# A graph attention edge loop: GpSimd copies the next set's source columns in the middle of the present set's gathers

## Chip, cores and metric

The kernel runs on one core of one Trainium2 chip. The metric is the device time of one execution in microseconds (us); lower is better. The median of three runs of the kernel before is 3767.73 us.

## The reference

A graph attention layer on 6250 nodes with 256 features and 200000 edges, followed by a mixture of 8 expert networks, each with a residual. The part that matters here, cut short:

```python
proj = (x @ Wp.T).reshape(-1, H, FO)                 # H = 8 heads of FO = 32
s = leaky_relu(scores_src[src] + scores_trg[trg])    # one score a head and edge
exp_s = exp(s - max(s))
denom = segment_sum(exp_s, trg)
out = segment_sum(proj[src] * (exp_s / denom[trg]), trg) + x @ Wskip.T
```

`src` is random, `trg` (the edges' `dst`) is sorted. So each edge needs a row of `proj` from a random place, and the rows of one target node are summed.

## The kernel before

The kernel runs its stages one after the other. Edge tables are built, then the node phase computes for each node a row of 264 floats (256 of the projection and 8 source scores) and stores it in DRAM as `proj_table`. The edge phase, which the change is about, walks over all edges. After it tokens are routed, the expert networks run, and the results are combined.

In the edge phase the edges are cut into subsets of 128, one edge a partition. Four subsets are a set (`SET = 4`), eight sets a round (`ROUND = 8`), and a loop goes over 49 rounds, whose body is written out for the eight sets `u = 0..7`. There are 392 sets and 1568 gathers. Row buffers are used in turn: `BUF = 4` of them, set `u` takes `k = u % BUF`.

Each engine has its own program, and semaphores tie them together. For a set:

- GpSimd waits until the weighing of the set that used the buffer last is done (`weigh_done`), copies the set's four source columns out of `src_tab` into the small tile `idx[k]` (L614), waits for that copy (`idx_ready`), and issues four indirect DMAs (L620), each of which gathers 128 rows of `proj_table` into `rows[k]`.
- VectorE compares target numbers (`onehot`, L699), TensorE transposes that (L641), ScalarE copies the transpose out (L832), TensorE multiplies it with the target scores (L651), and VectorE reduces the parts (L717).
- VectorE adds the gathered source scores (L723, waits for `gathered`), applies the slope (L726), ScalarE takes the exponential (L837, L840), and VectorE weighs the gathered rows (L733), which sets `weigh_done`. Every second set it also keeps a running maximum (L743, L747).
- TensorE sums the weighed rows of equal targets (L662), VectorE adds that to the accumulator (L755).

Steps of several sets are in flight together: the comparison is five sets ahead of the weighing, the reduction one. The orders on each engine are fixed by the program. SP issues nothing in this loop.

Of the kernel before, what the change touches and what calls it, by code (L numbers as in the profile page):

```python
# [15 lines left out]
I32 = mybir.dt.int32  # L16
# [5 lines left out]
P = 128  # L22
# [12 lines left out]
ROW = D + H  # L35

SUB = 128
SET = 4
G = 2 * SET
ROUND = 8  # L40
STEPS_A_ROUND = ROUND * SET // G
BUF = 4
# [32 lines left out]
def value_of(engine, count):  # L75

    return engine.snap(engine.to_reg(count))
# [7 lines left out]
def gnn_ffn(nc, x, src, dst, Wp, a_src, a_trg, Wskip, bias, Wr, br, ln_g, ln_b, W1, b1, W2, b2, out):  # L85
# [6 lines left out]
    with ExitStack() as ctx:  # L92
# [16 lines left out]
        with ExitStack() as edge_ctx:  # L109
            def esb(name, shape, dt=F32):  # L110
                return edge_ctx.enter_context(nc.sbuf_tensor(name, shape, dt))

            m.update(src_tab=esb("src_tab", [P, COLS], I32), dst_tab=esb("dst_tab", [P, COLS]),
                     place_tab=esb("place_tab", [P, (STEPS + AHEAD) * G]), key_tab=esb("key_tab", [P, (STEPS + AHEAD) * G]),
                     inside_tab=esb("inside_tab", [P, (STEPS + AHEAD) * G]),
                     base_tab=esb("base_tab", [P, STEPS + AHEAD]), tile_int=esb("tile_int", [1, 1 + STEPS + AHEAD], I32),
                     upper=esb("upper", [P, 1 + STEPS + AHEAD]), nextt=esb("nextt", [P, 1 + STEPS + AHEAD]),
                     passes=esb("passes", [1, 1], I32), st_parts=esb("st_parts", [P, NT + 2, ZC], BF16))
            edge_tables(nc, m, bank, src, dst)
            node_phase(nc, m, bank, x, Wp, a_src, a_trg, Wskip, bias, Wr, br, table, skip_rows)  # L120
            edge_phase(nc, m, bank, table)
# [424 lines left out]
def edge_phase(nc, m, bank, table):  # L546

    with ExitStack() as ctx:
        def sb(name, shape, dt=F32):
            return ctx.enter_context(nc.sbuf_tensor(name, shape, dt))  # L550
# [4 lines left out]
        def sems(name, n=BUF):  # L555
            return [sem(f"{name}{k}") for k in range(n)]

        def tiles(name, shape, dt=F32, n=BUF):
            return [sb(f"{name}{k}", shape, dt) for k in range(n)]

        idx, rows = tiles("idx", [P, SET], I32), tiles("rows", [P, SET, ROW])
        onehot, onehot_t = tiles("onehot", [P, SET, P], n=ROUND), tiles("onehot_t", [P, SET * P], BF16)
        onehot16 = [o[:].bitcast(BF16).rearrange("p s (e half) -> p s e half", half=2)[:, :, :, 1] for o in onehot]
        ident16 = sb("ident16", [P, P], BF16)
# [12 lines left out]
        idx_ready, gathered, onehot_ready, turned, turn_copied, z_ready, reduced = (sems(s) for s in (  # L577
            "idx_ready", "gathered", "onehot_ready", "turned", "turn_copied", "z_ready", "reduced"))
        added, scored, factor_ready, exp_ready, weigh_done, sum_done = (sems(s) for s in (
            "added", "scored", "factor_ready", "exp_ready", "weigh_done", "sum_done"))  # L580
# [4 lines left out]
        begun = m["begun"]  # L585
        block = ctx.enter_context(nc.Block())

        def over_passes(engine, body, after=None):

            _, (passes,) = nc.values_load_multi_w_load_instructions(  # L590
                m["passes"][0:1, 0:1], engines=[engine.engine], min_val=1, max_val=PASSES)
            with engine.Fori(0, passes) as w:
                with engine.Fori(0, IT) as it:
                    body(nc.s_assert_within(engine.snap(w * IT + it), 0, PASSES * IT,
                                            skip_runtime_bounds_check_because=BY_TABLE), it, w)
                if after:
                    after(w)
            return nc.s_assert_within(engine.snap(passes * IT), IT, PASSES * IT,
                                      skip_runtime_bounds_check_because=BY_TABLE)

        def counts(engine, c, n):

            values = [value_of(engine, 2 * c + q + 1) for q in range(n)]
            return lambda s: values[s // BUF]

        @block.gpsimd
        def _(pool):
            def body(c, it, w):
                at = counts(pool, c, 2)
                for u in range(ROUND):  # L610
                    k = u % BUF
                    pool.wait_ge(begun, 1)
                    pool.wait_ge(weigh_done[k], at(u))
                    nc.gpsimd.tensor_copy(idx[k][:], m["src_tab"][:, bass.ds(ROUND * SET * it + u * SET, SET)]  # L614
                                          ).then_inc(idx_ready[k], 1)
                    pool.wait_ge(begun, 1)
                    pool.wait_ge(idx_ready[k], at(u))
                    pool.wait_ge(weigh_done[k], at(u))
                    for i in range(SET):
                        nc.gpsimd.indirect_dma_start(  # L620
                            rows[k][:, i, :], None, table,
                            bass.IndirectOffsetOnAxis(ap=idx[k][:, i:i + 1], axis=0)).then_inc(gathered[k], 16)

            def forget_gathers(w):
                used = value_of(pool, 2 * IT * (w + 1) + 1)
                pool.wait_ge(begun, 1)
                for k in range(BUF):
                    pool.wait_ge(weigh_done[k], used)
                nc.gpsimd.inc_swdge_sem(gathered, [16 * SET * 2 * IT] * BUF, mode="sub")
                pool.sem_inc(forgotten, 1)  # L630

            over_passes(pool, body, forget_gathers)
# [895 lines left out]
```

## Time and profile before

| what | value |
|---|---|
| median of 3 runs | 3767.73 us (3758.66 to 3772.93) |
| profiled execution | 3771.49 us, span 3769.9 us |
| mean granted TensorE clock | 0.751 |
| busy: TensorE, VectorE, GpSimd, ScalarE | 2176.7, 2040.9, 1852.6, 863.2 us |
| edge loop, first to last copy on GpSimd | 245.1 to 2608.7 us |

The times of single instructions come from one profiled execution, in microseconds from the start of its span. DVE is VectorE, ACT ScalarE, POOL GpSimd, PE TensorE. A busy share is a mean over stages; in the edge loop no engine is busy all the time, so what sets its pace must be read from the order of events and from what each wait ended on. In the timeline the square brackets give the engine's idle time before an instruction and what ended it; "issue" means that the engine waited for nothing that the profile shows, "remote" that a semaphore ended the wait and the profile puts it to no instruction. Matmul ends are modelled.

### The profile page before, as it was taken

The page shows a single profiled execution, that of the slowest core. Times are in us where ns is not written, and L with a number is a line of the kernel's source. Part 1 is how long each engine was busy: PE and PEld are TensorE (multiplying, and loading weights), DVE is VectorE, ACT ScalarE, POOL GpSimd, SP SyncE. Part 2 cuts the span into 40 slices and gives each one's busy share as a digit, 9 for nine tenths or more (in the row PEclk, how much of TensorE's full clock was granted, in tenths as well). Part 3 has the DMA queues.
Part 4 walks back from the last instruction along what each step waited for, and adds up shares of the span by engine and source line. Part 5 has one row for each costly group of instructions (what it writes and reads, how often), then busy time and mean ns, then how long its engine had stood idle before and what let it go on. Part 6 is the DMA issues. An engine that isn't in the chain of part 4 may idle for free. (4 is left out here: it accounts for less than half of the span.)

```text
span 3769.9 us, 49193 instructions
## 1 busy us (share of the span) xinstructions
PE 2176.7 (58%) x12497; PEld 1816.9 (48%) x12498; DVE 2040.9 (54%) x5824; ACT 863.2 (23%) x2320; POOL 1852.6 (49%) x2221
## 2 busy tenths in 40 slices
PE   3765555555555555555555555555014369999990
PEld 3444444444444444444444434444003369999990
DVE  6554555545555445454455544556765546666654
ACT  1221111111111111111111111111011135555540
POOL 1026666666666666666666666665006522222110
PEclk7977777767677677777777877677555579999995
DMA  1333333333333333333333333332222232222116
GB/s 55 113 98 87 92 86 89 90 89 90 88 91 88 91 90 90 90 90 90 90 89 89 89 89 92 86 92 70 78 63 68 77 108 67 81 75 67 45 45 208
DMA packets 163795, 326.42 MB, mean 87 GB/s; under 512 B 41638, under 2 KB 95893, under 8 KB 163779
## 3 DMA queue, kind: packets, MB, share of 16 engines
q0 software_dynamic: 98560, 256.53, 25.1%
q1 hardware_dynamic: 45678, 50.33, 4.4%
q10 hardware_dynamic: 19540, 19.40, 1.6%
q14 instruction: 13, 0.10, 0.0%
q8 instruction: 4, 0.07, 0.0%
HBM read 278.03 MB, written 47.99 MB: 86 GB/s over the span
## 5 line engine op out<-in xcount | busy, mean ns | idle before, releaser
L620 POOL DMA_INDIRECT rows<-proj_table,idx x1568 | 1497.1, 955 | 684.7 <-issue 642.4
L662 PE MATMUL banks<-weighed,onehot 128*128 128x264 f32 x3136 | 1176.5, 539 | 1052.7 <-DVE weighed L733 741.2
L662 PEld LDWEIGHTS banks<-weighed,onehot 128*128 128x128 f32 x3136 | 797.8, 267 | 1244.7 <-issue 1076.0
L717 DVE TENSOR_REDUCE target<-banks 128x32 f32<-128x96 f32 x393 | 100.5, 256 | 907.2 <-remote 866.7
L733 DVE TENSOR_TENSOR weighed<-rows,banks 128x1024 f32<-128x1024 f32 x392 | 474.3, 1210 | 0.0
L837 ACT ACTIVATE banks<-score,neg_bound 128x32 f32<-128x32 f32 x392 | 114.1, 291 | 1497.1 <-DVE score L726 1104.7
L1435 POOL DMA_INDIRECT results_by_token<-yrow,goes_to x104 | 110.6, 1064 | 478.8 <-DVE yrow L1383 349.9
L832 ACT CAST onehot_t<-banks 128x512 bf16<-128x512 f32 x395 | 227.8, 577 | 458.1 <-remote 433.2
L699 DVE TENSOR_TENSOR onehot<-banks,key_tab 128x512 f32<-128x512 f32 x397 | 270.6, 682 | 0.0
L1322 ACT ACTIVATE hid<-banks,params 128x256 f32<-128x256 f32 x416 | 198.0, 478 | 267.4 <-PE banks L1278 260.9
L1177 POOL DMA_INDIRECT tokens_by_expert<-r_xn,slot x100 | 118.6, 1186 | 273.5 <-issue 230.7
L1278 PE MATMUL banks<-f_xth,w1h 128*128 128x256 f32 x832 | 236.3, 284 | 28.6 <-ACT hid L1322 16.0
L1371 DVE TENSOR_TENSOR hidl<-hid,hidh 128x256 fp32r<-128x256 f32 x416 | 169.9, 424 | 149.8 <-ACT hidh L1316 143.2
L614 POOL COPY idx<-src_tab 128x4 int32 x392 | 77.1, 197 | 342.3 <-issue 236.6
L1278 PE MATMUL banks<-f_xtl,w1h 128*128 128x256 f32 x832 | 234.0, 281 | 0.0
L1278 PE MATMUL banks<-f_xth,w1l 128*128 128x256 f32 x832 | 234.0, 281 | 0.0
L641 PEld LDWEIGHTS banks<-ident,onehot 128*128 128x128 bf16 x1584 | 155.1, 120 | 108.2 <-issue 54.0
L641 PE MATMUL banks<-ident,onehot 128*128 128x128 bf16 x1584 | 190.2, 255 | 3.9 <-DVE onehot L699 2.5
L723 DVE TENSOR_TENSOR raw_score<-rows,target 128x32 f32<-128x32 f32 x392 | 73.2, 187 | 195.9 <-DMA rows<-proj_table,idx 99.4
L1278 PEld LDWEIGHTS banks<-f_xth,w1h 128*128 128x128 f32 x832 | 158.3, 190 | 32.6 <-ACT hid L1322 17.4
L1291 PE MATMUL banks<-w2h,hidh 128*128 128x256 f32 x832 | 170.5, 286 | 0.0
L1291 PE MATMUL banks<-w2l,hidh 128*128 128x256 f32 x832 | 166.1, 281 | 0.0
(240 smaller groups left out, 3219.9 us busy)
## 6 DMA issues: line engine op xcount, KB each, us to landing
rows<-proj_table,idx POOLq DMA_INDIRECT x1568
w_raw<-in_L_ffn_W_dram POOLq DMA_DIRECT2D x16, 1024.0 KB
xrow<-tokens_by_expert SPq DMA_DIRECT2D x106, 128.5 KB
c_y<-results_by_token SPq DMA_DIRECT2D x10, 1120.0 KB
proj_table<-trow ACTq DMA_DIRECT2D x50, 128.9 KB
xin<-in_x_dram SPq DMA_DIRECT2D x50, 125.0 KB
skip_rows<-srow ACTq DMA_DIRECT2D x50, 125.0 KB
r_skin<-skip_rows SPq DMA_DIRECT2D x25, 250.0 KB
```

The costliest lines, as they stand in the source:

```text
L620: nc.gpsimd.indirect_dma_start(rows[k][:, i, :], None, table, bass.IndirectOffsetOnAxis(ap=idx[k][:, i:i + 1], axis=0)).then_inc(gathered[ ...
L641: mm = nc.tensor.matmul(turn_bank[s % 2][:, i * P:(i + 1) * P], onehot16[s % ROUND][:, i, :], ident16[:], start=True, stop=True)
L662: mm = nc.tensor.matmul(acc_bank[u // 2 % 2][:, 0:ROW], onehot[u][:, i, :], weighed[:, k * SET + i, :], start=(u % 2 == 0 and i == 0), sto ...
L699: nc.vector.tensor_tensor(onehot[s % ROUND][:], node_row[s % 2].unsqueeze(1).to_broadcast(shape), m["key_tab"][:, bass.ds(ROUND * SET * it ...
L733: nc.vector.tensor_tensor(weighed[:, k * SET:(k + 1) * SET, 0:D].rearrange("p s (h f) -> p s h f", h=H), rows[k][:, :, 0:D].rearrange("p s ...
L832: nc.scalar.copy(onehot_t[s % BUF][:], turn_bank[s % 2][:]).then_inc(turn_copied[s % BUF], 1)
L837: nc.scalar.activation(factor[u % 2], score[k][:], ACT.Exp, bias=m["neg_bound"][:]).then_inc(factor_ready[k], 1)
L1177: nc.gpsimd.indirect_dma_start(xg, bass.IndirectOffsetOnAxis(ap=slot[u][k][:], axis=0), xn[:, u, k, :], None).then_inc(sent[u], 16)
L1278: mm = nc.tensor.matmul(h_bank[j % HB][:, 0:TOK], w[:, s, k, at], v[:, k, :], start=(k == 0 and n == 0), stop=(k == KD - 1 and n == 2))
L1291: mm = nc.tensor.matmul(y_bank[h][:, 0:D], v[:, j, h * P:(h + 1) * P], w[:, s, j, :], start=(j == 0 and n == 0), stop=(j == JH - 1 and n = ...
L1322: nc.scalar.activation(hid[:, j, :], h_bank[j % HB][:, 0:TOK], ACT.Gelu, bias=params[:, s, B1 + j:B1 + j + 1]).then_inc(h_ready[j % HB], 1)
L1371: nc.vector.tensor_tensor(hidl[:, j, :], hid[:, j, :], hidh[:, j, :].bitcast(F32), ALU.subtract).then_inc(hid_low, 1)
```

## The change

The four `idx` tiles become eight, one for each set of a round. The copy of a set's source columns moves: the first set of a round is copied at the head of the round, every other one between the second and the third gather of the set before it. The wait for `weigh_done` ahead of the copy is gone; the one ahead of the gathers stays, as does the wait for the copy.

```diff
-        idx, rows = tiles("idx", [P, SET], I32), tiles("rows", [P, SET, ROW])
+        idx, rows = tiles("idx", [P, SET], I32, n=ROUND), tiles("rows", [P, SET, ROW])
...
+                def sources(u):
+                    nc.gpsimd.tensor_copy(idx[u][:], m["src_tab"][:, bass.ds(ROUND * SET * it + u * SET, SET)]
+                                          ).then_inc(idx_ready[u % BUF], 1)
+
+                sources(0)
                 for u in range(ROUND):
                     k = u % BUF
-                    pool.wait_ge(begun, 1)
-                    pool.wait_ge(weigh_done[k], at(u))
-                    nc.gpsimd.tensor_copy(idx[k][:], m["src_tab"][:, bass.ds(ROUND * SET * it + u * SET, SET)]
-                                          ).then_inc(idx_ready[k], 1)
                     pool.wait_ge(begun, 1)
                     pool.wait_ge(idx_ready[k], at(u))
                     pool.wait_ge(weigh_done[k], at(u))
                     for i in range(SET):
                         nc.gpsimd.indirect_dma_start(
                             rows[k][:, i, :], None, table,
-                            bass.IndirectOffsetOnAxis(ap=idx[k][:, i:i + 1], axis=0)).then_inc(gathered[k], 16)
+                            bass.IndirectOffsetOnAxis(ap=idx[u][:, i:i + 1], axis=0)).then_inc(gathered[k], 16)
+                        if i == SET // 2 - 1 and u + 1 < ROUND:
+                            sources(u + 1)
```

## Rows read from the trace of the kernel before

**Rows 1.** Busy by stretch: stretch, length, PE, PEld, DVE, ACT, POOL, clock, DMA, GB/s.

```profile
245.00:2615.00 2370.00, 1316.55 (x6257) 1021.87 (x6256) 1213.24 (x3125) 419.66 (x1174) 1573.97 (x1960) 0.73 0.34 89
```

**Rows 2.** Costliest groups of the page: busy us, mean ns, idle before, releaser.

```profile
L620 POOL DMA_INDIRECT rows<-proj_table,idx x1568 | 1497.1, 955 | 684.7 <-issue 642.4
...
L733 DVE TENSOR_TENSOR weighed<-rows,banks 128x1024 f32<-128x1024 f32 x392 | 474.3, 1210 | 0.0
```

**Rows 3.** Timeline of GpSimd, one set: start, duration, instruction, idle before.

```profile
1003.74 0.19 POOL L614 COPY idx<-src_tab 128x4 int32 x1
1004.70 0.97 POOL L620 DMA_INDIRECT rows<-proj_table,idx  x1 [0.77 <-issue]
1005.97 0.95 POOL L620 DMA_INDIRECT rows<-proj_table,idx  x1 [0.30 <-issue]
1007.23 0.94 POOL L620 DMA_INDIRECT rows<-proj_table,idx  x1 [0.30 <-issue]
1008.48 0.95 POOL L620 DMA_INDIRECT rows<-proj_table,idx  x1 [0.30 <-issue]
1009.43 0.19 POOL L614 COPY idx<-src_tab 128x4 int32 x1
```

**Rows 4.** Lines L614 and L743: durations ns min/median/max, first and last start.

```profile
L614 POOL COPY idx<-src_tab x392: 185/193/271, 245.1 to 2608.7; 128x4 int32 x196
```

```profile
L743 DVE TENSOR_TENSOR masked<-weighed,inside_tab x196: 215/218/274, 261.8 to 2624.1; 128x64 f32<-128x64 f32 x196
```

**Rows 5.** Waits of the edge loop (245 to 2615): us in total, times, longest.

```profile
DVE target L717 <- remote: 866.7, 229, 7.9
...
POOL idx L614 <- DVE weighed L733: 103.5, 50, 4.2
DVE raw_score L723 <- DMA rows<-proj_table,idx: 99.4, 49, 3.3
```

**Rows 6.** Timeline of all engines, a stretch in which VectorE falls behind.

```profile
1010.90 1.21 DVE L733 TENSOR_TENSOR weighed<-rows,banks 128x1024 f32<-128x1024 f32 x1
...
1015.42 0.31 PE L651 MATMUL banks<-st_w,onehot_t 128*128 128x24 bf16 x4
...
1017.96 0.26 DVE L717 TENSOR_REDUCE target<-banks 128x32 f32<-128x96 f32 x1 [5.12 <-remote]
...
1019.37 1.20 DVE L733 TENSOR_TENSOR weighed<-rows,banks 128x1024 f32<-128x1024 f32 x1
...
1028.21 1.21 DVE L733 TENSOR_TENSOR weighed<-rows,banks 128x1024 f32<-128x1024 f32 x1
...
1029.65 0.21 POOL L614 COPY idx<-src_tab 128x4 int32 x1 [3.12 <-DVE weighed L733]
...
1031.38 1.21 DVE L733 TENSOR_TENSOR weighed<-rows,banks 128x1024 f32<-128x1024 f32 x1
...
1035.57 1.21 DVE L733 TENSOR_TENSOR weighed<-rows,banks 128x1024 f32<-128x1024 f32 x1
```

**Rows 7.** Timeline, a set that VectorE takes as soon as it lands.

```profile
1059.99 0.20 POOL L614 COPY idx<-src_tab 128x4 int32 x1
1060.95 0.97 POOL L620 DMA_INDIRECT rows<-proj_table,idx  x1 [0.77 <-issue]
...
1067.57 0.19 DVE L723 TENSOR_TENSOR raw_score<-rows,target 128x32 f32<-128x32 f32 x1 [2.15 <-DMA rows<-proj_table,idx]
...
1069.23 1.21 DVE L733 TENSOR_TENSOR weighed<-rows,banks 128x1024 f32<-128x1024 f32 x1
```

**Rows 8.** Timeline, scatters of later stages that another engine releases.

```profile
2823.33 0.41 ACT L1122 COPY r_xn<-r_xn 125x256 f32<-125x256 f32 x1 [2.27 <-DVE r_xn L1065]
2824.66 1.19 POOL L1177 DMA_INDIRECT tokens_by_expert<-r_xn,slot  x1 [1.85 <-ACT r_xn L1122]
...
3079.77 0.41 DVE L1383 TENSOR_TENSOR yrow<-banks,params 128x256 f32<-128x256 f32 x1
3080.70 0.97 POOL L1435 DMA_INDIRECT results_by_token<-yrow,goes_to  x1 [7.28 <-DVE yrow L1383]
```

## The prediction, made before the change was run

> **What bounds the kernel now.** I read first the busy times by stretch, to find where the change acts. The edge loop fills 2370 us of the 3769.9 us span, and GpSimd is its busiest engine with 1574 us (66%), ahead of TensorE with 1317 us and VectorE with 1213 us [rows 1]. The costliest GpSimd group there is the 1568 gathers, 1497 us, with 685 us of idle time just before them; VectorE's largest single piece is the weighing, 1.21 us a set [rows 2]. Nothing is at 100%, so the question is whether GpSimd's idle time is waiting or a fixed cost of its own chain.
>
> GpSimd's order of time answers it. A copy starts at 1003.74, takes 0.19, the first gather follows 0.77 after the copy's end, the next ones each 0.30 after the one before, and the next copy starts at 1009.43, right at the end of the last gather [rows 3]. The reader is to see that the engine waits for nobody there: one set is 0.19 + 0.77 + 3.81 of gathers + 3 x 0.30 = 5.67, read directly as 5.69 us. The copies run from 245.1 to 2608.7 [rows 4], so 391 steps took 2363.6 us, 6.05 us each; 391 x 5.69 = 2225 us of it, 94%, is this chain. The remainder, 139 us, is mostly in the waits: before the copy GpSimd stood 50 times, 103.5 us in all, until a weighing had given a buffer back [rows 5].
>
> Why does it ever wait for VectorE, which needs far less than 5.69 us a set? The mixed timeline shows it. The weighings start at 1010.90, 1019.37 and 1028.21, 8.47 and 8.84 us apart; in between the score reduction starts at 1017.96 after 5.12 us of idle time, more than 2 us after even the last group of matmuls of its kind ahead of it was over by its modelled end (1015.42 + 0.31). Then GpSimd waits 3.12 us for the weighing, and the next weighings follow after 3.17 and 4.19 us (1031.38, 1035.57) [rows 6]. These waits of the reduction for a release that the profile puts to no instruction add up to 867 us in the loop [rows 5]. So in some stretches TensorE's results reach VectorE late, VectorE falls behind GpSimd until the four row buffers are used up, GpSimd pauses, and VectorE catches up. At other times VectorE waits for the gathers (99 us, 49 times) [rows 5], as at 1067.57 [rows 7]. GpSimd's chain is the pace, the late stretches add the pauses.
>
> **The change, part by part.**
>
> Set order on GpSimd. Before: copy, four gathers. After: the first set of a round of 8 as before; for the other 7 the copy has been made between gathers two and three of the set before. There are 392 sets in 49 rounds, so 343 copies move.
>
> What is removed: for 343 sets the 0.77 between copy and first gather. I read it as the time from a release to the start: the gather waits for its own copy's semaphore, so it can't stand ready behind it. The nearest rows for this reading are scatters of other stages that another engine releases: one starts 0.92 after the ScalarE copy that it waits for (2823.33 + 0.41 to 2824.66), one 0.52 after VectorE's product (3079.77 + 0.41 to 3080.70) [rows 8]. No GpSimd copy precedes either. After the change the copy lies two gathers earlier, so the first gather can queue behind the last gather of the set before, at the 0.30 of the queued ones [rows 3], if its buffer is free.
>
> What is added in the middle: the copy's 0.19, which also stood there before, and the gap from it to gather three. That gap without a wait isn't in the trace. Above it is bounded by the 0.77 of today; below by 0 (the next gather's start-up runs under the copy). I take 0.30, as each other gather that waits for nothing has it. The copy itself started within 0.01 of the gather's end, so I give it no gap.
>
> Sum of a moved set: before 0.19 + 0.77 + 3 x 0.30, after 0.19 + 4 x 0.30; it saves 0.47 us. 343 x 0.47 = 161 us. With 0.77 after the copy the saving is 0, with 0 it is 343 x 0.77 = 264 us.
>
> The removed wait before the copy costs nothing by itself: the same wait for the weighing still stands ahead of the gathers. Queued behind it on GpSimd are only the gathers of that set and the copy after the second of them; nobody else waits for that copy. The added tiles are 16 bytes a partition, no transfer is added, the gathers' number, size and order stay, and SP's queue isn't touched in the loop.
>
> What is late next: the four buffers. A set that VectorE takes at once needs from copy (1059.99) to the weighing's end (1069.23 + 1.21) 10.45 us [rows 7]; four sets of 5.69 are 22.76, so 12.3 us of lead can be lost before GpSimd must pause. It paused once in 392 / 50 = 7.84 sets, so the chain TensorE to VectorE loses 12.3 / 7.84 = 1.57 us a set against it, and takes 7.26 us a set in a mean over such stretches. This last number I keep. The new mean set is 5.69 - 161 / 392 = 5.28 us, four are 21.12; a set needs 0.77 from its release, 9.49 from its first gather (1060.95 to 1070.44) and 0.19 for the copy inside it, 10.45, so 10.67 us can be lost. At 7.26 - 5.28 = 1.98 a set that takes 5.39 sets: 73 pauses instead of 50. At 103.5 / 50 = 2.07 us each they cost 151, 47 us more. Net: 161 - 47 = 114 us.
>
> VectorE's and GpSimd's accesses: copies took 185 to 271 ns with a median of 193, VectorE's product L743, which has both inputs in SBUF, 215 to 274 ns with a median of 218 [rows 4]. So whatever the two do to each other was at most 0.08 us each time; I cost it at nothing in the sum, since the copy already ran beside VectorE before.
> The Trainium skill, SBUF — State Buffer, section Who interferes with whom, speaks against the new place: a VectorE instruction with two SBUF inputs shares the read port with a GpSimd instruction that reads SBUF, and the later one stands still until the first has ended. The trace agrees in sign at most (0.271 against 0.193 us) [rows 4]; by the rule the estimate is rival E below, 75 us less gain, by the rows the term is 0.
>
> **The rivals.**
>
> A, the forecast: 161 us won, some 47 given back as more pauses.
>
> B, the pauses don't grow: the late stretches of TensorE go with the gathers themselves (the weighings came quickly again just after GpSimd's pause before 1029.65 [rows 6]), and then they shorten with them. The whole 161 us stays: 3771.5 - 161 = 3610, on the scale of the median 3607. Against it: the weighings of that stretch lay 8.47 and 8.84 us apart while sets of gathers took 5.69, so something slower than the gathers set their pace [rows 3, 6].
>
> C, no change: the gap of 0.77 belongs to any gather behind a copy and simply moves with it. For it: every copy in the loop is followed by it. Against it: the 0.52 and 0.92 behind other engines [rows 8]. Or the chain TensorE to VectorE is the true pace and takes back all. Either way 3768.
>
> D, slower: one mechanism, TensorE's late stretches get longer because gathers follow closer. It decides from the mean set time at which the pauses eat the 161 us: (103.5 + 161) / 2.07 = 128 pauses, one in 3.06 sets, 10.67 / 3.06 = 3.48 us a set above 5.28, so 8.76 us. The rows show 8.47 and 8.84 in a bad stretch [rows 6], so such sets exist, but today's mean over good and bad is 7.26. At 9.2 us there are 144 pauses, 298 us, 34 us net: 3802.
>
> E, shared port: each moved copy stands behind one VectorE product, or holds it, on the path, 343 x 0.22 = 75 us [rows 4]; 3654 + 75 = 3729.
>
> **How the numbers follow.** The profiled execution took 3771.5 us (1.6 beside its span), the median is 3767.7, 3.8 less; the forecast is 3771.5 - 114 - 3.8 = 3654 us. A has 0.46 (its own range 3625 to 3700, from pauses that double the growth to ones that grow by a third of it), B 0.20, C 0.17, D 0.12, E 0.05. The range runs from 3595, B with part of the lower bound of the gap behind the copy, to 3775, which takes in C; D and the corners are left out. What this kernel's measurement can tell from no change is 0.5%, 19 us: faster are A, B and E with 0.71, the same is C with 0.17, slower is D with 0.12.
>
> **What would show it.** In the changed kernel's profile: on GpSimd a copy between the second and third gather, a gap of 0.30 (not 0.77) before the gather behind it, and 0.30 between the last gather of a set and the first of the next, so sets of 5.2 us where nothing is waited for; 0.77 once in eight sets. The copy no longer waits for the weighing; the waits stand before first gathers, more often than 50 and some 150 us in all. VectorE's waits for the gathers shrink from 99 us; its late reductions stay near 867 us, or more. The stages behind the loop keep their lengths. The prediction is wrong if the gap behind the moved copy is 0.77, if the pauses add up to over 260 us, or if sets without a wait still take 5.7 us.

## The result and the profile after

The change makes the kernel slower: a median of 3968.9 us against 3765.5 us for the kernel before on the same chip, a ratio of 1.0542 (95% interval 1.0525 to 1.056). Forecast were 3654 us and a range that ended at 3775. The profiled execution has a span of 3974.9 us, 205.0 more than before. The loss lies in the edge loop: from the first gather's start to the last one's it took 2566 us (248.5 to 2814.4), before 2367 (246.3 to 2613.5). The stages behind it keep their lengths to within some 4 us.

Busy times over the edge loop, the view of [rows 1]:

```profile
core 0: us, PE busy (x) PEld busy (x) DVE busy (x) ACT busy (x) POOL busy (x), PEclk, DMA share, GB/s
245.00:2817.00 2572.00, 1276.02 (x6241) 995.95 (x6241) 1207.16 (x3121) 422.83 (x1171) 1575.26 (x1960) 0.71 0.31 82
```

No engine does more work than before: GpSimd 1575 us against 1574, VectorE 1207 against 1213. The stretch is longer, so the added time is waiting. TensorE's granted clock is 0.71 against 0.73, hardly a difference.

GpSimd's order of time shows whether the chain got shorter:

```profile
start us, us, engine line op out<-in xcount [idle before <-releaser]
1011.49 0.19 POOL L612 COPY idx<-src_tab 128x4 int32 x1
1011.84 0.97 POOL L622 DMA_INDIRECT rows<-proj_table,idx  x1 [0.16 <-POOL idx L612]
1013.12 0.95 POOL L622 DMA_INDIRECT rows<-proj_table,idx  x1 [0.30 <-issue]
1014.38 0.95 POOL L622 DMA_INDIRECT rows<-proj_table,idx  x1 [0.30 <-issue]
1015.63 0.95 POOL L622 DMA_INDIRECT rows<-proj_table,idx  x1 [0.30 <-issue]
1016.59 0.19 POOL L612 COPY idx<-src_tab 128x4 int32 x1
```

It did. From copy to copy a set takes 5.10 us instead of 5.69 [rows 3]: the copy stands in the middle, the gather behind it starts after 0.16 instead of 0.77 (it doesn't depend on this copy, though the profile names it as the releaser here), and no gap was added anywhere else.

Where it was lost shows in the same trace a little later, all engines, only the lines that matter here:

```profile
1015.80 2.02 PE L666 MATMUL banks<-weighed,onehot 128*128 128x264 f32 x8 [0.30 <-DVE weighed L737]
...
1017.65 0.39 PE L645 MATMUL banks<-ident,onehot 128*128 128x128 bf16 x4
...
1017.88 0.25 PE L655 MATMUL banks<-st_w,onehot_t 128*128 128x24 bf16 x4
...
1020.71 0.26 DVE L721 TENSOR_REDUCE target<-banks 128x32 f32<-128x96 f32 x1 [4.73 <-remote]
...
1022.34 1.21 DVE L737 TENSOR_TENSOR weighed<-rows,banks 128x1024 f32<-128x1024 f32 x1
...
1023.70 3.71 PE L666 MATMUL banks<-weighed,onehot 128*128 128x264 f32 x8 [5.57 <-issue]
...
1027.25 0.39 PE L645 MATMUL banks<-ident,onehot 128*128 128x128 bf16 x4
...
1027.47 0.25 PE L655 MATMUL banks<-st_w,onehot_t 128*128 128x24 bf16 x4
...
1032.18 0.59 ACT L836 CAST onehot_t<-banks 128x512 bf16<-128x512 f32 x1 [7.34 <-remote]
1032.18 0.26 DVE L721 TENSOR_REDUCE target<-banks 128x32 f32<-128x96 f32 x1 [7.91 <-remote]
1033.59 1.21 DVE L737 TENSOR_TENSOR weighed<-rows,banks 128x1024 f32<-128x1024 f32 x1
...
1035.61 0.97 POOL L622 DMA_INDIRECT rows<-proj_table,idx  x1 [6.12 <-DVE weighed L737]
```

VectorE's reduction of the target scores (L721) at 1032.18 started after 7.91 us without work. Which scores it reads follows from the order of the programs: TensorE issues the scores of set u + 2 just ahead of the sum of set u, and VectorE reduces set u + 2 between the weighings of sets u and u + 1. So its scores are those of 1017.88, done by their modelled end at 1018.13, 14.0 us earlier; those of 1027.47 are the next set's. At the same moment ScalarE starts its copy (L836) of the transposes of 1017.65. Two engines are let go at once by results that TensorE had computed long before: it is not VectorE that is slow to start.

The trace also records when semaphores were updated, which is how one engine signals to another that its work is done. TensorE's groups of 1015.80 (sums), 1017.65, 1017.88, 1023.70, 1027.25 and 1027.47 have their updates at 1032.04, 1032.10, 1032.16, 1032.25, 1032.31 and 1032.37. The matmuls of these six groups take 7.0 us by the trace and can't have run in 0.33 us: they had run, and only the signals of their ends came late, in one burst, 2.55 us after GpSimd had gone idle.

The weighings are 11.25 us apart (1022.34, 1033.59), the four buffers are used up, and GpSimd stands for 6.12 us until a weighing gives one back. It is the picture of [rows 6], with longer waits. The waits over the loop (in total, times, longest), the view of [rows 5]:

```profile
DVE target L721 <- remote: 1104.5, 187, 12.1
...
ACT onehot_t L836 <- remote: 784.6, 185, 10.1
POOL rows L622 <- DVE weighed L737: 586.8, 138, 7.1
POOL rows L622 <- issue: 388.5, 1341, 2.1
...
POOL rows L622 <- POOL idx L612: 15.3, 89, 1.0
```

GpSimd's pauses went from 50 (103.5 us) to 138 (586.8 us); the longest wait of the reduction from 7.9 to 12.1 us. They aren't spread evenly: 102 of the waits before a first gather last over 1 us, and 85 of these stand ahead of the sets u = 0 and u = 4, once in a turn of the four buffers. The account closes: before, 391 sets of 5.69 and 139 us of remainder. Now 343 sets of 5.10 and 49 first sets of a round at 5.76, 2031 us, and 587 us of pauses, of which some 138 x 0.30 = 41 would have been gaps anyway: 2577, measured 2566. The chain won some 194 us, the remainder lost some 400.

### The profile page after: what moved, and what is told of

Same layout as the page of the kernel before. It is cut to its first block and busy times, and to the rows that moved or that the text cites. A ratio compares the mean times of both kernels' runs of the same rounds, so it can differ in the third digit from the quotient of the medians.

```text
span 3974.9 us, 48752 instructions
## 1 busy us (share of the span) xinstructions
PE 2139.7 (54%) x12497; PEld 1794.4 (45%) x12498; DVE 2037.0 (51%) x5824; ACT 866.8 (22%) x2320; POOL 1854.2 (47%) x2221
## 5 line engine op out<-in xcount | busy, mean ns | idle before, releaser
L622 POOL DMA_INDIRECT rows<-proj_table,idx x1568 | 1498.8, 956 | 990.6 <-DVE weighed L737 586.8
L666 PE MATMUL banks<-weighed,onehot 128*128 128x264 f32 x3136 | 1152.5, 529 | 1294.1 <-DVE weighed L737 1128.5
L666 PEld LDWEIGHTS banks<-weighed,onehot 128*128 128x128 f32 x3136 | 785.3, 263 | 1477.0 <-issue 1313.0
L721 DVE TENSOR_REDUCE target<-banks 128x32 f32<-128x96 f32 x393 | 100.5, 256 | 1199.0 <-remote 1111.7
L836 ACT CAST onehot_t<-banks 128x512 bf16<-128x512 f32 x395 | 228.4, 578 | 808.0 <-remote 791.2
L1295 PE MATMUL banks<-w2h,hidl 128*128 128x256 f32 x832 | 165.9, 281 | 0.0
```

The lines of the kernel that those rows point to most:

```text
L622: nc.gpsimd.indirect_dma_start(rows[k][:, i, :], None, table, bass.IndirectOffsetOnAxis(ap=idx[u][:, i:i + 1], axis=0)).then_inc(gathered[ ...
L666: mm = nc.tensor.matmul(acc_bank[u // 2 % 2][:, 0:ROW], onehot[u][:, i, :], weighed[:, k * SET + i, :], start=(u % 2 == 0 and i == 0), sto ...
L836: nc.scalar.copy(onehot_t[s % BUF][:], turn_bank[s % 2][:]).then_inc(turn_copied[s % BUF], 1)
L1295: mm = nc.tensor.matmul(y_bank[h][:, 0:D], v[:, j, h * P:(h + 1) * P], w[:, s, j, :], start=(j == 0 and n == 0), stop=(j == JH - 1 and n = ...
```

## The experiments

Two theories of the late results were at hand. By the first, TensorE gets on (or its results get out) only in the gaps between gathers, less a dead part of each; the remedy is longer gaps or less work for TensorE. By the second, what counts is how many gathers per us go out in a burst, whatever each moves and however the gaps lie. Against both stood the plainer causes: the place of the copy, the tiles, the bytes, the chain's own capacity. The diffs are against the changed kernel, except where said. In the table "set" is the time from copy to copy where nothing is waited for, "rate" the gathers of a set by it, "late" VectorE's waits of the score reduction that the profile puts to no instruction (245 to 2600 us; before: to 2615), "pauses" GpSimd's waits for a weighing over the loop.

| kernel | set us | rate per us | late us, times | pauses us, times | ratio to before (95%) |
|---|---|---|---|---|---|
| e3, four 64-wide copies, last one waited for | 6.12 | 0.654 | none | none | 1.0314 (1.0297 to 1.0331) |
| f4, one gap of 1.3 us | 6.05 | 0.661 | none | none | 1.0245 (1.0228 to 1.0262) |
| f3, four even gaps of 0.53 | 6.01 | 0.666 | none | none | 1.021 (1.0193 to 1.0227) |
| h3, four even gaps of 0.49 | 5.84 | 0.685 | 18.2, 7 | none | 0.9886 (0.9853 to 0.992) |
| before | 5.69 | 0.703 | 866.7, 229 | 103.5, 50 | 1 |
| e1, copy at the end | 5.69 | 0.703 | 668.7, 192 | 71.8, 59 | 0.9997 (0.9986 to 1.0009) |
| e2, 0.72 us copy in the middle | 5.63 | 0.710 | 834.0, 216 | 126.3, 50 | 1.0088 (1.0066 to 1.0111) |
| f2, four even gaps of 0.41 | 5.53 | 0.723 | 827.0, 173 | 154.7, 46 | 1.0117 (1.0086 to 1.0148) |
| f1, four even gaps of 0.36 | 5.34 | 0.749 | 920.4, 174 | 322.0, 82 | 1.0392 (1.0367 to 1.0418) |
| the change | 5.10 | 0.784 | 1011.2, 171 | 586.8, 138 | 1.0542 (1.0525 to 1.056) |

All of these do the whole work. The chips differ: the kernel before took 3719.3 us beside the e runs, 3716.5 beside f, 3770.1 beside g and 3766.2 beside h, so only ratios are compared. Ratios within 2% of 1 (e1, e2, f2, h3) are small effects, to be read with their intervals.

**The copy behind the last gather.** Tiles, the missing wait and the early issue stay; only the place goes back.

```
-                        if i == SET // 2 - 1 and u + 1 < ROUND:
+                        if i == SET - 1 and u + 1 < ROUND:
```

> The copy of the next set stands behind the fourth gather instead of the second; the eight tiles and the missing wait for the weighing stay as changed. Theory 1 (TensorE's late results come on mainly while GpSimd is between gathers, and the long gap of 0.96 us that each set had before is what they need): the gather again waits for its own copy, the gap of 0.77 behind the copy is back, sets of 5.7 us, about 3768 us. Theory 2 (what counts is how many gathers run per time, wherever the gap is): also 3768. Theory 3 (the eight tiles or the missing wait before the copy do the harm): stays near 3969.

3717.7 us, ratio 0.9997. GpSimd's order of time:

```profile
1504.52 0.19 POOL L612 COPY idx<-src_tab 128x4 int32 x1
1505.48 0.96 POOL L622 DMA_INDIRECT rows<-proj_table,idx  x1 [0.77 <-issue]
...
1510.21 0.19 POOL L612 COPY idx<-src_tab 128x4 int32 x1
```

The 0.77 is back, although nothing in the code waits before the copy, and so are 5.69 us a set and the time of before. Tiles and wait are worth nothing; the place alone does it. The expected times were in the scale of the first chip; by the ratio theories 1 and 2 hold and theory 3 falls.

**A longer copy in the middle.** The copy writes 640 columns (0.72 us) instead of 4.

```
-                    nc.gpsimd.tensor_copy(idx[u][:], m["src_tab"][...]
+                    nc.gpsimd.tensor_copy(idx[u][:].rearrange("p (r s) -> p r s", s=SET),
+                        m["src_tab"][...].unsqueeze(1).to_broadcast([P, 160, SET])
```

> The changed kernel with the copy between gathers two and three widened to 640 columns (the four indices repeated), an estimated 0.7 us instead of 0.19, so sets of some 5.6 us without a wait, in one long gap in the middle of a set, on a GpSimd that is busy and not waiting. Theory 1: one gap of about 0.9 us is there again, about 3770 us. Theory 2: also about 3770 to 3800. Theory 3: stays at 3969 plus what the wider copies cost.

3754.3 us, ratio 1.0088. With the copy in its new place but 5.63 us a set, nearly all of the loss is gone: the place hurts only as far as it brings the gathers closer. Theories 1 and 2 both expected that.

**Four copies of one column, 64 wide, one behind each gather.** The last copy of a set is followed by the first gather of the next, which waits for it.

```
+                def sources(u, i):
+                    nc.gpsimd.tensor_copy(idx[u][:, i, :],
+                        m["src_tab"][:, bass.ds(ROUND * SET * it + u * SET + i, 1)].to_broadcast([P, 64])
...
-                        if i == SET // 2 - 1 and u + 1 < ROUND:
-                            sources(u + 1)
+                        if u + 1 < ROUND:
+                            sources(u + 1, i)
```

> The changed kernel with the copy cut into four copies of one column, one behind each gather, each widened to 64 columns: four gaps of some 0.4 to 0.45 us and no long one, sets of some 5.5 us. Theory 1 (each gap has a dead part, the long gap does the work): clearly slower than the kernel with one long gap, 3850 or more. Theory 2 (rate alone): between, by the set's length, 3780 to 3850.

3833.7 us, ratio 1.0314: the 0.77 stays in one place, a set takes 6.12 us and GpSimd's chain is the whole bound. There is no late reduction and no pause in the trace. That the time lies in the range of theory 2 is luck: the range was made for sets of 5.5 us, and the run decides nothing between the two.

**A quarter of the bytes.** Each gather fetches 66 of a row's 264 floats; the rest of the products is computed on zeros.

```
-                            rows[k][:, i, :], None, table,
+                            rows[k][:, i, 198:ROW], None, table.rearrange("n (a b) -> (n a) b", a=4),
```

> The changed kernel with gathers of 66 of the 264 floats of a row: as many gathers and descriptors, a quarter of the bytes; the rest of each row buffer is zero, so the sums are not the layer's. If the bytes moved into SBUF hold TensorE up: the late reductions all but vanish, the loop falls to GpSimd's chain, 392 x 5.1 = 2000 us, and the whole to some 3400. If it is GpSimd's own work on a gather (the making of its descriptors): no change, 3940 to 3980.

3979.7 us, ratio 1.0706 (1.0684 to 1.0729), with sets of 5.09 us. Its waits to 2600 us:

```profile
DVE target L723 <- remote: 997.8, 168, 16.8
...
POOL rows L622 <- DVE weighed L739: 504.7, 104, 7.0
```

The lateness stays with a quarter of the bytes; the amount moved is not the cause. (The expected 3940 to 3980 us was in the scale of another chip; beside its own kernel before the run is even a little slower than that.)

**Four even gaps.** Each gather has a copy of one column behind it, made for the gather after the next one, so that none is waited for. N columns set the gap: 4, 64, 200, and later 150.

```
+                    nc.gpsimd.tensor_copy(idx[u][:, i, :],
+                        m["src_tab"][:, bass.ds(ROUND * SET * it + u * SET + i, 1)].to_broadcast([P, N])
...
+                for i in range(SET + 1):
+                    sources(i // SET, i % SET)
...
+                        v = SET * (u + 1) + i + 1
+                        if v < SET * ROUND:
+                            sources(v // SET, v % SET)
```

> Four narrow copies (4 columns each) for a set, one behind each gather, none of them waited for: gaps of 0.35 us four times, no long gap, sets of 5.3 us. Theory 1 (each gap helps by what it is longer than a dead part of some 0.13 us): the four together give 0.9 us against 1.3 before and 0.75 in the changed kernel, so still slow, ratio to before 1.04 to 1.06. Theory 1b (each gap has a threshold between 0.30 and 0.40): late results remain if it lies above 0.35, ratio 1.03 or more; else GpSimd's chain alone, 0.94. Theory 2 (rate of gathers): 1.04.

3865.3 us, ratio 1.0392.

> The same with copies of 64 columns: gaps of 0.41 us four times, sets of 5.5 us, 0.2 less than before. The run with gaps of 0.40, 0.40, 0.40 and 1.01 had no wait of GpSimd for the weighing at all. Theory 1: 1.1 us of useful gap a set, less than before, ratio 1.01 to 1.03. Theory 1b (threshold per gap): no late results, GpSimd's chain alone, some 70 us less than before, ratio 0.97 to 0.98. Theory 2: 1.02.

3764.1 us, ratio 1.0117. The two runs come out about as theories 1 and 2 expected; a threshold for each gap (1b, 0.97 to 0.98) falls.

> The same with copies of 200 columns: gaps of 0.52 us four times, sets of 5.96 us. Theory 1 (useful gap 1.56 us a set) and 1b: next to no pauses, the loop is 392 x 5.96 = 2336 us, ratio 1.01. Theory 2: also 1.01.

3794.4 us, ratio 1.021 instead of 1.01, late results gone; now the chain of 6.01 us a set is the cost.

**One gap of the same sum.** The mid copy with 1140 columns (the edit of the longer copy with 285 in place of 160): the other three gaps stay at 0.30.

> The changed kernel with one copy in the middle of a set, widened to 1140 columns: one gap of 1.3 us and three of 0.30, sets of 6.0 us. Theory 1 (useful gap 1.67 us): next to no pauses, loop 392 x 6.02 = 2360 us, ratio 1.015 to 1.02. Theory 1b (three of four gaps are under the threshold): pauses remain, 100 us and more, ratio 1.05 or more. Theory 2: 1.015.

3808.4 us, ratio 1.0245, again no late result. One gap of 1.3 us and three of 0.30 do what four of 0.53 do, and e2, with one long gap, lies between before and f2 in its pauses as it does in its rate. So how the gaps are shared out makes no difference that these runs show; the rate does.

**Three gathers a set.** Is the chain TensorE to VectorE just unable to take a set in 5.1 us? The fourth gather of each set is left out (its rows stay zero), all other work stays, and a mid copy of 1552 columns (388 in place of 160) fills the set up to 5.14 us.

```
-                    for i in range(SET):
+                    for i in range(SET - 1):
```

> The changed kernel with three gathers a set instead of four (the fourth subset's rows stay zero, so the sums are not the layer's) and the copy in the middle widened to 1552 columns, so that a set still takes 5.1 us on GpSimd: the same sets per time for TensorE, VectorE and ScalarE, but a quarter less gathering and about 2.2 us a set between gathers. Theory 1 (TensorE gets on between gathers): no late results, no pauses, loop 392 x 5.1 = 2000 us, ratio to before 0.92. Rival (the chain TensorE, VectorE, ScalarE can't do a set in 5.1 us, whatever GpSimd does): pauses as in the changed kernel, ratio 1.05 or more. Rival, rate of gathers per time: 3.9 gathers in 6.6 us before the pauses, now 3 in 5.1, less than before: also 0.92.

3455.0 us, ratio 0.9165 (0.9149 to 0.918). VectorE's waits have no late reduction; what is left of them in front of its adding of the source scores is

```profile
DVE raw_score L731 <- DMA rows<-proj_table,idx: 202.6, 233, 3.8
```

The engines can take a set in 5.14 us; at 0.584 gathers per us they do. By its ratio alone the run fits theory 1 and the rate alike; what falls is the chain's own capacity.

**Less work for TensorE.** Two of the four sum matmuls of each set are left out.

```
-                for i in range(SET):
+                for i in range(SET // 2):
```

> The changed kernel with two of the four matmuls of each set's sum left out (half the edges are not summed); GpSimd's program is untouched. Theory 1: TensorE needs 16 instead of 24 passes a set, so two thirds of the time between gathers; the sets of 5.1 us offer 1.27 us: few pauses, ratio 0.93 to 0.98. Theory 2 (late results come from the rate of gathers alone, whatever TensorE has to do): stays at 1.05 to 1.07.

3931.9 us, ratio 1.0437 (1.0419 to 1.0456).

```profile
DVE target L721 <- remote: 1034.9, 107, 15.5
...
POOL rows L622 <- DVE weighed L737: 476.6, 93, 7.1
```

Then the operands of the sums written as fp32r, which rounds the weighed rows, in the changed kernel and in the kernel before:

```
-        weighed = sb("weighed", [P, BUF * SET, ROW])
+        weighed = sb("weighed", [P, BUF * SET, ROW], F32R)
```

> The changed kernel with the sum's matmuls on operands written as fp32r instead of fp32 (the weighed rows are rounded): all edges are summed, with fewer passes; I expect 4 instead of 16 a set, 12 in all instead of 24. Theory 1: next to no pauses, the loop comes down to GpSimd's chain of 5.1 us a set, some 2010 us, ratio 0.92. Theory 2: 1.05 to 1.07.

3880.9 us, ratio 1.0302 (1.0266 to 1.0337), pauses of 474.0 us, 122 times.

> The kernel before with the same fp32r sums. Theory 1: its pauses (about 100 us) go, sets of 5.69 us, 2230 us of loop, ratio 0.97; so against this one the copy in the middle should be worth what was predicted of it, 5% less time in the run beside. Theory 2: no change, 1.00.

3725.7 us, ratio 0.9878 (0.9861 to 0.9894). TensorE's busy time from 245 to 2600 us falls from 1167 in the changed kernel to 850 (half the sums) and 657 (fp32r), and the late results remain, in fewer and longer waits: 171 of them (1011.2 us) in the changed kernel, 107 (1034.9) and 118 (957.7). The first theory wanted ratios of 0.93 to 0.98 and 0.92 for the two, and falls as far as TensorE's work goes. The second, "whatever TensorE has to do", wanted 1.05 to 1.07 for both and 1.00 for the kernel before; 1.0437, 1.0302 and 0.9878 lie under that. So TensorE's work has a part, the smaller one: the pauses over the loop go from 586.8 us to 511.6 and 474.0. The fp32r sums bring 1 to 2%, with either placement. In both fp32r runs the granted clock was 0.50 from 245 to 2600 us, the lower of its two levels (1.2 GHz), against 0.71 in the changed kernel; what the same sums would do at the higher level isn't shown.

**Half the rows.** Each gather fetches 64 rows instead of 128 (the others stay zero); it takes 0.91 us instead of 0.95.

```
-                            rows[k][:, i, :], None, table,
-                            bass.IndirectOffsetOnAxis(ap=idx[u][:, i:i + 1], axis=0)
+                            rows[k][0:P // 2, i, :], None, table,
+                            bass.IndirectOffsetOnAxis(ap=idx[u][0:P // 2, i:i + 1], axis=0)
```

> The changed kernel with gathers of 64 rows instead of 128 (the other half of each buffer stays zero, so the sums are not the layer's): as many gathers, each with half the descriptors. How long GpSimd needs for one is not known; between 0.5 and 0.95 us. If TensorE is held up by each descriptor: no or few late results though the sets take less than 5.1 us; ratio to before under 0.93. If it is held up by each gather as such (its start or its completion): late results and pauses as in the changed kernel or worse, ratio 1.03 or more.

4004.9 us, ratio 1.0629 (1.0593 to 1.0665), about 0.80 gathers per us. Its waits from 245 to 2815 us:

```profile
DVE target L725 <- remote: 1135.7, 180, 14.0
...
POOL rows L623 <- DVE weighed L741: 615.9, 148, 7.8
```

> The same with the copy in the middle widened to 1440 columns, which brings the set to 4.5 to 6.2 us, whatever a short gather takes: the half-row gathers at about the rate at which full ones were late. Per descriptor: no pauses, the loop is GpSimd's chain alone. Per gather: pauses if the set is shorter than 5.7 us.

The same with a mid copy of 1440 columns: 3857.6 us, ratio 1.0241 (1.0206 to 1.0276), sets of 6.12 us, no late result. This one decides nothing alone: at 0.654 per us whole gathers weren't late either. The run before it does: 0.80 gathers of 64 rows are some 51 rows per us, and were late, while f3's 0.666 of 128 rows, some 85 per us, were not. So it is not the rows per time, as e4 showed for the bytes, but the gathers per time.

**Between before and f3.** The even gaps with 150 columns.

> Four even copies of 150 columns: gaps of some 0.48 us, sets of 5.8 us, 0.69 gathers per us. Theory 2 (TensorE is late when the gathers come faster than one in 1.43 to 1.49 us): few pauses, at the bottom of the curve, ratio 1.00 to 1.01. No gain over the kernel before is expected.

3725.5 us, ratio 0.9886 (0.9853 to 0.992): some 1% faster than the kernel before, with all of the work done. No gain was expected. GpSimd's order of time, and VectorE's waits to 2600 us:

```profile
1010.89 0.32 POOL L614 COPY idx<-src_tab 128x150 int32 x1
1011.38 0.96 POOL L627 DMA_INDIRECT rows<-proj_table,idx  x1 [0.17 <-issue]
1012.35 0.32 POOL L614 COPY idx<-src_tab 128x150 int32 x1
1012.84 0.97 POOL L627 DMA_INDIRECT rows<-proj_table,idx  x1 [0.17 <-issue]
```

```profile
DVE raw_score L733 <- DMA rows<-proj_table,idx: 1008.6, 387, 5.4
...
DVE target L727 <- remote: 18.2, 7, 4.2
```

A gather starts every 1.46 us, and VectorE now waits for the gathers in nearly every set instead of for TensorE. TensorE's clock is no rival here: it was 0.71 from 245 to 2600 us in this run and 0.68 in f3, which were not late, and 0.73 in the kernel before, which was.

**Three gathers without the filling.** As g1, with the narrow copy: 3.87 us a set, 0.78 gathers per us, for as long as nothing is waited for.

> The changed kernel with three gathers a set (the fourth subset's rows stay zero) and the narrow copy: sets of 3.9 us, 0.78 gathers per us, as dense as in the changed kernel. Theory 2: late results and pauses are back although there are a quarter fewer gathers; 1176 gathers at an average of 0.61 to 0.69 per us are a loop of 1700 to 1930 us, ratio 0.84 to 0.90. If the number of gathers a set were what counts: no pauses, loop 1520 us, ratio 0.79.

3399.0 us, ratio 0.9018 (0.8987 to 0.905). Late reductions (584.3 us, 134 times) and pauses (516.2 us, 205 times) are back at the rate of 0.78. The run doesn't separate more than that: with its pauses a set took 5.07 us in the mean, near g1's 5.14, and the chain's own capacity may have a part in the pauses. Its ratio lies just above the 0.84 to 0.90 that theory 2 wanted.

## Why the prediction was wrong

**What bounds the kernel: right as far as it went.** GpSimd's chain was the pace and the late stretches added the pauses. Whether the chain itself made the late stretches was left to rivals B and D; the sum took them as given. It did make them: in e3, f3, f4, g1, h2 and h3 they are gone, or down to 7 waits.

**The moved copy: right in sign, small in size.** The gap behind it was put at 0.30 between bounds of 0 and 0.77; it is 0.16. A moved set saves 0.59, not 0.47: 343 x 0.59 = 202 us, not 161. Rival C's reading, that the gap moves with the copy, is wrong: it belongs to the gather that follows a copy it has to wait for (e1).

**What is late next: this step failed.** It kept the 7.26 us that the chain TensorE to VectorE was to take in a mean set and the 2.07 us of a mean pause, so that the pauses were to grow from 50 to 73 and cost 151 us. They grew to 138 at 586.8 / 138 = 4.25 us; the prediction's own sign of being wrong, pauses over 260 us, came. The formula was unsound already for the kernel before: 392 sets of 7.26 us would be 2846 us, and the loop took 2367, 6.05 us a set. It lets the lead of 12.3 us be lost evenly and be whole again after each pause, which 2.07 us of standing still can't do. Run backwards for the changed kernel it gives 9.95 us of lead lost in 2.84 sets, so a set of 8.60 us, where the trace has 6.55. Neither figure is a length of anything in the trace. What the trace shows in its place is a cycle: while gathers run densely TensorE's signals are held back, GpSimd fills the four buffers and stands, and then they come. Of the recorded updates of TensorE's semaphores in the changed kernel's loop 649 came more than 3 us behind the modelled end of their matmuls, and 481 of these in GpSimd's pauses of over 1 us, which are a quarter of the time.

**Rival D had the mechanism, 12%, and the wrong price.** "TensorE's late stretches get longer because gathers follow closer" is what happened. Its number of pauses, 128 to break even and 144 in its own case, was nearly right (138). But it let each pause keep its 2.07 us, so that it priced a net loss of 34 us; with pauses twice as long it is some 200. The range left D out, and its price would not have reached the result either.

**Rivals B and E.** B let the stretches shorten with the gathers; they lengthened. For E no sign: VectorE's products with two SBUF inputs kept their lengths in the changed kernel, the one that the prediction named at 218 ns in the mean,

```profile
L747 DVE TENSOR_TENSOR masked<-weighed,inside_tab 128x64 f32<-128x64 f32 x178 | 38.9, 218 | 0.0
```

and the one of the source scores at 193, before 187 (below).

**What stays open.** That the signals of TensorE's ends are late, and not its matmuls, is seen in the semaphore records. In f3 every recorded update of TensorE's three kinds of groups lies within 0.34 us of the modelled end; in the kernel before those of the target scores lie 5.7 us behind it in the median and up to 15.1, in the changed kernel up to 19.1. VectorE's weighings and ScalarE's copies have theirs 0.01 us behind it in every run. By which path a gather holds TensorE's signals back is not shown. Nor do the runs part the rate of gathers from the share of time that GpSimd spends in them, since they take 0.91 to 0.97 us in all runs. It is not simply that the signals get out only between gathers: in the kernel before 68% of TensorE's recorded updates in the loop fall into the span of a gather, as far as GpSimd's spans can be trusted. The onset lies between 0.661 and 0.703 gathers per us for one long gap (f4, the kernel before) and between 0.666 and 0.723 for even ones (f3, f2), for this loop. h3 at 0.685 is on the edge: VectorE seldom had to wait, but a third of the target scores' updates came over 1 us late. Whether the same figures hold for other transfers or engines wasn't tried.

## What to carry to other kernels

Before shortening the chain of an engine that issues transfers, look for waits in other engines that the profile puts to no instruction: they may come from that engine's own rate, and then a shorter chain lengthens them. Find by the order of the programs which instruction such a wait belongs to; the last one ahead of it need not be it. Vary the rate on purpose, both ways, with filler of a known length; here the best of it (0.9886) had its gathers a little further apart than the kernel before, in even gaps, not closer. Cost a wait behind a buffer ring by how its length changes too, not by its number times today's mean, and hold a mean that a formula yields against the mean that the trace has.

## What the runs showed of the hardware

The late results set in within a narrow step of rate: none at 0.666 gathers per us, 7 waits in the whole loop at 0.685, 192 to 229 at 0.703. A quarter of the bytes (e4), half of the rows (h1) or less busy time of TensorE (g2, g3) leave them in place: 958 to 1035 us from 245 to 2600 us, against 1011 for the change. The Trainium skill, SBUF — State Buffer, section Who interferes with whom, says that PE and ACT never wait on anyone. It says so of the SBUF ports, and no run here shows TensorE waiting for one; but when TensorE's results reach the others does depend on what GpSimd does (late waits of 0 against 1011 us, f4 and the change).

The same section's rule on VectorE instructions with two SBUF inputs, which rival E was built on, does show once the copy is long. VectorE's groups from 245 to 2600 us (busy, mean ns), first of the changed kernel, then of f4 with its 1.14 us copy:

```profile
L727 DVE TENSOR_TENSOR raw_score<-rows,target 128x32 f32<-128x32 f32 x357 | 69.0, 193 | 102.7 <-issue 98.7 <-DMA rows<-proj_table,idx 3.9
```

```profile
L729 DVE TENSOR_TENSOR raw_score<-rows,target 128x32 f32<-128x32 f32 x382 | 532.6, 1394 | 654.0 <-DMA rows<-proj_table,idx 654.0
```

One of these products beside its copy, in f4's order of time:

```profile
1007.00 1.79 DVE L729 TENSOR_TENSOR raw_score<-rows,target 128x32 f32<-128x32 f32 x1 [0.95 <-DMA rows<-proj_table,idx]
...
1007.59 1.14 POOL L612 COPY idx<-src_tab 128x1140 int32 x1
```

The product of 193 ns lasts 1394 ns in the mean, 1.2 us more, which is about one copy; this one ends 0.06 us behind the copy. It is recorded as begun before the copy, and why it wasn't done first these rows don't explain. In the runs of even gaps, whose copies are short, it stays at 188 to 214 ns. A long copy doesn't always meet it: with 1.40 us in h2 it is 217 ns, and there the other product, 218 ns in the changed kernel, takes 418. So a long filler on GpSimd can have a price on VectorE that a row of short ones hasn't, which here lay under GpSimd's own chain.
